# Another order of first loads, half turns of late x tiles, selection transfers in four column parts, and a two-tile down step first

**Profiler page.** One profiled execution on the slowest core, in us unless ns is written; L12 is line 12 of the kernel. 1 busy time (PEld: TensorE's weight loads), 2 busy tenths in 40 slices (PEclk: granted clock), 3 DMA queues, 4 the chain that ended last, 5 costly groups with the idle time before them and its releaser, 6 DMA issues.

```text
span 4196.3 us, 45887 instructions; the slowest of 8 cores (4138.3 to 4196.3 us)
## 1 busy us (share of the span) xinstructions
PE 4104.6 (98%) x19008; PEld 1862.8 (44%) x19008; DVE 1571.9 (37%) x1670; ACT 732.7 (17%) x667; POOL 341.4 (8%) x609
## 2 busy tenths in 40 slices
PE   6999999999999989899999999999999999999999
PEld 3444444444444434344444444444444444444444
DVE  4100000000006977989980897888501101100110
ACT  2200000000002466589830000000000000000000
POOL 1000000000000101000110000000000000000000
PEclk9999999999999889899999999999999999999999
DMA  9345545445448476776766766666766656655664
GB/s 231 76 91 95 100 92 96 88 97 100 91 92 205 85 184 157 196 191 147 179 123 153 150 142 126 141 134 136 158 139 141 134 101 120 141 108 105 139 125 93
DMA packets 219246, 545.76 MB, mean 130 GB/s; under 512 B 19872, under 2 KB 87456, under 8 KB 214944
## 3 DMA queue, kind: packets, MB, share of 16 engines
q0 software_dynamic: 87120, 323.11, 45.0%
q1 hardware_dynamic: 67408, 125.84, 8.9%
q10 hardware_dynamic: 64512, 93.88, 6.9%
HBM read 751.52 MB, written 97.52 MB: 202 GB/s over the span
## 4 chain that ended last, share of the span: by engine, by line
PE 95%; DMA 4%; DVE 0%; issue 0%; ACT 0%; ACTq 0%; POOL 0%; DVEq 0%; POOLq 0%
PE q L413 95%; DMA z_scr<-zst 2%; DMA wst<-wbF 1%; DMA wsx<-wgF 0%; DMA xb<-x 0%; DVE lns L738 0%; PE q L438 0%; ACT xT L616 0%; ACTq L582 0%; ACT stg L565 0%; DVE xn L759 0%; ACTq L570 0%; ACT zst L579 0%; DVE zb L989 0%; DVE pT L968 0%
## 5 line engine op out<-in xcount | busy, mean ns | idle before, releaser
L413 PE MATMUL q<-wst,xT 128*128 128x512 f16 (+1 forms) x7264 | 1615.6, 385 | 45.0 <-ACT zst L579 33.6
L413 PE MATMUL q<-xT,wst 128*128 128x512 f16 x5504 | 1188.1, 379 | 0.0
L413 PEld LDWEIGHTS q<-wst,xT 128*128 128x128 f16 x7264 | 720.0, 99 | 926.3 <-issue 164.0
L413 PEld LDWEIGHTS q<-xT,wst 128*128 128x128 f16 x5504 | 538.6, 98 | 649.4
L413 PE MATMUL q<-wst,pT 128*128 128x512 f16 x3200 | 701.1, 379 | 1.3 <-DVE pT L968 1.3
L413 PEld LDWEIGHTS q<-wst,pT 128*128 128x128 f16 x3200 | 313.0, 98 | 379.1 <-issue 1.8
L858 DVE SCALAR_TENSOR_TENSOR junkD<-sel,mid,junkD 128x5504 f16<-128x5504 f16 x80 | 476.1, 5952 | 8.7 <-DVE junkD L855 0.5
L590 ACT ACTIVATE junkA<-sel,mid 128x5504 int8<-128x5504 f16 x96 | 468.7, 4882 | 42.5 <-issue 19.4
L413 PE MATMUL q<-wst,pTx 128*128 128x512 f16 x2048 | 461.6, 379 | 0.0
L770 DVE TENSOR_REDUCE mx<-g 128x8 f32<-128x64 f32 x1 | 0.2, 220 | 1130.4 <-ACT h L561 1130.4
L413 PEld LDWEIGHTS q<-wst,pTx 128*128 128x128 f16 x2048 | 200.4, 98 | 241.6
(11 more groups left out here) (78 smaller groups left out, 777.5 us busy)
## 6 DMA issues: line engine op xcount, KB each, us to landing
wst<-wuF POOLq DMA_DIRECT2D x172, 512.0 KB, 6.3
wst<-wdF POOLq DMA_DIRECT2D x168, 512.0 KB, 5.1
wst<-wgF POOLq DMA_DIRECT2D x155, 512.0 KB, 8.4
wst<-wbF POOLq DMA_DIRECT2D x64, 512.0 KB, 8.5
sel<-s_scr SPq DMA_DIRECT2D x8, 2752.0 KB, 25.3
msk<-s_scr SPq DMA_DIRECT2D x8, 2752.0 KB, 21.5
ms_scr<-msk SPq DMA_DIRECT2D x8, 2752.0 KB, 12.2
s_scr<-stg ACTq DMA_DIRECT2D x168, 128.0 KB, 4.6
```

The source lines that it names most:

```text
L413: ins = tensor.matmul(out, lhsT, rhs, start=start, stop=stop)
```

**Timings so far.**

| what | us |
|---|---|
| timed runs, two | 4324.88 and 4757.4 |
| profiled execution, its own time | 4197.89 |
| its span, slowest core (core 0) | 4196.3 |
| spans of the other seven cores | 4138.3 to 4176.7 |
| TensorE busy | 4104.6 (98%) |
| VectorE busy | 1571.9 (37%) |
| ScalarE busy | 732.7 (17%) |

**Reference program.**

```python
# x: (2, 4096, 4096) float32, 8192 tokens of 4096
xn = _layernorm(x, axis=-1)

# first branch: gated MLP of inner width 11008, half of the gate values set to 0 per token
s = silu(einsum('bsh,ih->bsi', xn, w_gate))
k = int(0.5 * I)
_, idx = top_k(-abs(s), k)          # the k smallest magnitudes of each token
s = s with those positions set to 0.0
s = s * einsum('bsh,ih->bsi', xn, w_up)
attn = einsum('bsi,hi->bsh', s, w_down)

# second branch: base layer (4096 x 4096) and 8 experts of rank 16
base = einsum('bsd,od->bso', xn, W_base) + b_base
gate = softmax(xf @ W_gate.T)
thr = sigmoid(xf @ W_thr + b_thr[0]) * 0.125
w = max(gate - thr, 0), normalised to sum 1 per token (0 if none is left)
h = einsum('nd,erd->ner', xf, A_w)
moe = einsum('ner,ne,eor->no', h, w, B_w) * 2.0

y = x + attn + base + moe
```

**Patch.** Items keep their order, but the x tiles stand elsewhere among them: x0, then items 0 and 1, x1, items 2 to 7, x2 and x3, and so on. Each x tile is loaded as two column halves with a semaphore each, and the statistics of a half start when that half is there. Tiles 5, 6 and 7 are turned in two halves (two PSUM banks' worth each) between the matmul groups. Every `sel`, `msk` and `ms_scr` transfer is issued as four transfers of 2752 columns. In the down stage the two-tile item is the first of a column, no longer the last.

```diff
-DSUBS = [(k, min(4, IT - k)) for k in range(0, IT, 4)]
+DSUBS = [(0, 2)] + [(k, 4) for k in range(2, IT, 4)]
...
 STEPS = [0, 1, [(0, 0), (1, 0)], 2, [(2, 0)], 3, [(3, 0)],
-         [(0, 1), (1, 1), (2, 1), (3, 1)], 5, [(4, 0)], [(4, 1)], 6, [(5, 0)], [(5, 1)],
-         7, [(6, 0)], [(6, 1)], [(7, 0)], [(7, 1)]]
+         [(0, 1), (1, 1), (2, 1), (3, 1)], [(4, 0)], (5, 0), [(4, 1)], (5, 1),
+         [(5, 0)], (6, 0), [(5, 1)], (6, 1), [(6, 0)], (7, 0), [(6, 1)], (7, 1),
+         [(7, 0)], [(7, 1)]]
...
-X_AT = {0: (0, 1), 3: (2,), 6: (3,), 11: (4,), 14: (5,), 16: (6,), 19: (7,)}
+X_AT = {0: (0,), 2: (1,), 8: (2, 3), 12: (4,), 16: (5,), 17: (6,), 19: (7,)}
...
     def n_ld(t):
-        return 16 * (t // 2 + 1 if t % 2 == 0 else t // 4 + 1)
+        return 64 * (t // 2 + 1 if t % 2 == 0 else t // 4 + 1)
...
-        dX = [sem("dX0"), sem("dX1")]
+        dX = [[sem(f"dX{i}{h}") for h in range(2)] for i in range(2)]
...
             def ld_sel(t):
                 sync.wait_ge(dSS[t], 16 * NW)
                 b = sel_of(t)
-                sync.dma_start(out=sel[b][:, :], in_=s_h[t, :, :]
-                               ).then_inc(dLD[b], 16)
+                for q in range(4):
+                    c = slice(q * (I // 4), (q + 1) * (I // 4))
+                    sync.dma_start(out=sel[b][:, c], in_=s_h[t, :, c]).then_inc(dLD[b], 16)
...
-                sync.dma_start(out=msk[:, :], in_=s_h[t, :, :]).then_inc(dLM, 16)
+                for q in range(4):
+                    c = slice(q * (I // 4), (q + 1) * (I // 4))
+                    sync.dma_start(out=msk[:, c], in_=s_h[t, :, c]).then_inc(dLM, 16)
...
-                sync.dma_start(out=ms_h[t * 128:(t + 1) * 128, :], in_=msk[:, :]
-                               ).then_inc(dMS, 16)
+                for q in range(4):
+                    c = slice(q * (I // 4), (q + 1) * (I // 4))
+                    sync.dma_start(out=ms_h[t * 128:(t + 1) * 128, c], in_=msk[:, c]
+                                   ).then_inc(dMS, 16)
...
-                    gpsimd.dma_start(out=xb[t % 2][:, :],
-                                     in_=x_h[t * 128:(t + 1) * 128, :]
-                                     ).then_inc(dX[t % 2], 16)
+                    for h in range(2):
+                        gpsimd.dma_start(
+                            out=xb[t % 2][:, h * 2048:(h + 1) * 2048],
+                            in_=x_h[t * 128:(t + 1) * 128, h * 2048:(h + 1) * 2048]
+                        ).then_inc(dX[t % 2][h], 16)
...
-            def turn(t):
+            def turn(t, fills=range(4)):
                 tensor.wait_ge(vXN, t + 1)
                 banks = T_BANK[t]
-                for f in range(4):
+                for f in fills:
...
-                if not isinstance(grp, list):
+                if isinstance(grp, int):
                     turn(grp)
+                    continue
+                if isinstance(grp, tuple):
+                    turn(grp[0], range(2 * grp[1], 2 * grp[1] + 2))
                     continue
...
             for e in range(4, 8):
                 gate(e)
+            gate(8)
+            turned(5, range(2))
             scalar.preload_act_table(AT.Sqrt)
-            turned(5)
             rstd(6)
             scalar.preload_act_table(AT.Silu)
-            gate(8)
             gate(9)
-            turned(6)
+            turned(5, range(2, 4))
             scalar.preload_act_table(AT.Sqrt)
             rstd(7)
             scalar.preload_act_table(AT.Silu)
-            gate(10)
-            gate(11)
-            turned(7)
-            for e in range(12, 16):
-                gate(e)
+            for t in (6, 7):
+                for h in range(2):
+                    gate(2 * t - 2 + h)
+                    turned(t, range(2 * h, 2 * h + 2))
+            gate(14)
+            gate(15)
...
-                vector.wait_ge(dX[t % 2], 16 * (t // 2 + 1))
                 for q in range(8):
+                    if q % 4 == 0:
+                        vector.wait_ge(dX[t % 2][q // 4], 16 * (t // 2 + 1))
                     di(vector.bn_stats(L[:, 6 * q:6 * q + 6],
                                        xb[t % 2][:, 512 * q:512 * (q + 1)]))
```

More of the change, by code:

```diff
@@ L302, in _ @@
                 if k + 1 < NM:
-                    sync.wait_ge(dMS, 16 * (k + 1))
+                    sync.wait_ge(dMS, 64 * (k + 1))
                     ld_msk(MORD[k + 1])
-            sync.wait_ge(dMS, 16 * NM)
+            sync.wait_ge(dMS, 64 * NM)
             sync.wait_ge(pG, NEB)
@@ L610, in count, with turned @@
                 count_half(n, 1)
-            def turned(t):
-                for f in range(4):
+            def turned(t, fills=range(4)):
+                for f in fills:
                     scalar.wait_ge(pTR, 4 * t + f + 1)
@@ L888, in mask @@
                 dw()
-                vector.wait_ge(dLM, 16 * (MORD.index(t) + 1))
+                vector.wait_ge(dLM, 64 * (MORD.index(t) + 1))
                 vector.tensor_tensor(out=msk[:, :], in0=msk[:, :], in1=S[:, :],
```

**Forecast.** The prediction took the kernel as bound by TensorE, busy 98% of the profiled execution. 4198 us less 11 (front), 8 (base) and 1 (down) gives 4178; about 4 us go back, so 4182 us, range 4130 to 4300.

**Outcome.** The kernel now needs 0.55% less time.

The changed kernel takes 4202.54 us (median of 43 timed executions, lowest 4153.11) where the kernel before takes 4234.66 us (41 executions, lowest 4179.51). The ratio is 0.9945, 95% interval 0.9922 to 0.9969: about 0.55% less. The two medians alone would give 0.9924; they include executions in which a whole die ran at a lower clock, which the ratio leaves out.

A forecast was written before the change was run, and what follows sets the result against it.

The forecast's parts named there:

- 4198 - 11 - 8 - 1 gives 4178: Whole kernel: 11 us from the front, 8 from base and 1 from down off 4198 us; about 4 us go back, so 4182.
- Front: Front, TensorE's waits: 4 us won from the start, 3 from the weight wait, 4 from the late copies, 11 us in sum.
- Base stage: Base stage, 33.6 us of waits for copies held up by stores: finer pieces let small stores in sooner, 8 us won.
- Down stage: End of the down stage: ending with four-matmul steps, which outlast the 680 ns adds, shortens the last drain by 1 to 2 us.
- The rival: Base stage: finer pieces delay weight loads and z stores, both 30 us stalls double; with lower clock 4290 us; slower by over 2%: 0.06.

**Why the prediction was right in direction and wrong in its terms.**

The main cause of the 0.55%: the four column parts of the selection transfers make a late TensorE cheap. When TensorE falls some 30 us behind the selection inside the base stage, base copies and their stores to `z_scr` fall under the 2.75 MB selection transfers; a store then takes 30 to 35 us, and TensorE waits 38 to 49 us for its banks. (A core that is late from the front on brings its selection along and pays nothing extra: four such cores before took 1670.5 to 1687.6 us, with no such wait.) With 27.3 us of extra matmuls at the start of the base stage, the base and up stages took 1738.1 us with whole transfers and 1700.6 us with four parts. In the profiles of kernels without added matmuls, what makes it late is a stretch of some 160 us at a granted clock of 0.81, 30 us of work: four cores with whole transfers that had it from 1334 us on took 1717.1 to 1736.0 us, four with parts that had it from 1386 us on 1689.8 to 1695.6 us, and cores without it 1679.0 us before and 1679.1 us after the change. That the clock by itself costs only its 30 us, two cores show that had whole transfers and the stretch from 1697 us on: 31.5 us more than their neighbours, and no wait for a bank. In timed executions below 4260 us, 17 of 26 before lie at 4216 us or above, and five of 30 after. That this mechanism is what moved them is inferred from the profiles: no execution of before that took 4216 us or more was profiled.

How the 0.55% divides between a cheaper stretch and fewer of them is not measured, but the clocks speak for cheaper. With the parts alone, the four cores with a stretch in the front and another in the base stage ended at 4179.1 to 4186.4 us, at mean clocks of 0.981 to 0.983; with whole transfers the stages of such a core add up to an estimated 4225 us. Of the changed kernel's 30 executions 22 hold a core at a mean clock of 0.983 or less, and 17 of these 22 took 4204 us or less. Of 17 executions of before whose clocks are on record, those run beside the kernel with the parts alone, nine hold such a core, and all nine took 4221 us or more. The match is loose, since half clock behind waits lowers the mean as well.

What stays open is why the timed runs of the two halves of the change show no gain: the parts alone gave a ratio of 0.9999 (interval 0.9952 to 1.0047), the rest of the change alone 1.0016 (0.9962 to 1.0070). That the two need one another is not shown; the intervals are as wide as the effect. The chip matters too: on the one that ran the two kernels with added matmuls, before took 4149 to 4153 us in five of its nine executions below 4260 us, and there little is to be won.

Point by point:

- **"4198 - 11 - 8 - 1 gives 4178", from the profiled execution.** The first step that failed was the starting point. The profiled 4197.89 us was one of the shorter executions of before, whose median is 4234.66 us. The 4182 us forecast, read as 0.4% off the profiled one, is near the 0.55% measured; read against the median it says 1.2%, double what happened. The measured 4202.54 us lies inside the range of 4130 to 4300 us.
- **Front: 4 us from the start, 3 from a weight wait, 4 from late copies.** All of it failed; 0 us were measured. The first base result comes at 1265.7 to 1268.8 us before and 1265.5 to 1269.3 us after. TensorE's first turn did start earlier (19.64 for 21.92 us), and the 6.9 us weight wait did go, but the third x tile took its place: the chain shows it landing 29.5 us after its issue, and its group starts at 62.68 us, before at 62.91 us. The DMA engines are 97 to 99% busy for the first 120 us in both kernels, so a new order only chooses which tile is late. The late copies gave 6.8 us back at 114 us and took 7.6 us in three waits of 2.53 us, since the second half of each late tile is turned right before the group that reads it. With the new x order and the loads in halves alone, the base stage began 1 us earlier on the mean.
- **Base stage: a quarter of 33.6 us of waits, 8 us on the slowest core.** The mechanism, small stores and weights getting between finer pieces, is right, and its size was misjudged both ways. On a core that is on time it is 0: base is 11 us shorter (504.3 to 493.3 us), and the up stage 11 us longer (1174.7 to 1185.8 us), part of it a wait of up to 12.8 us for masks. On a core that is made late inside the base stage it is 37 us (1738.1 to 1700.6 us). The step that failed was to take the 33.6 us as a fixed cost of core 0; that core ran for 160 us at a clock of 0.81 shortly before, and the sum did not look at the clock at all. The selection paid: VectorE's wait for `sel` loads went from 39 to 65 us before to 67 to 106 us after.
- **Down stage: 1 to 2 us from a shorter drain.** The drain did shrink: the last adds end 1.9 us after TensorE before (core 0) and 0.8 us after it in the changed kernel. But waits for `wdF` grow from at most 1.9 us to as much as 5.5 us, and to 14.5 us with the selection transfers whole. The down stage took 1194.3 us before, 1195.1 us after, 1201.5 us with everything but the parts, and 1198.1 us with this step and the added matmuls in the base stage. Put first, the short step leaves the third weight item of a column 10.5 us to land (48 matmuls) instead of some 14 us (64 matmuls). Not shown is why the four parts make this loss smaller.
- **The rival, both 30 us z stores doubled by the finer pieces, 4290 us.** It did not come: the longest single wait for `zst` fell from 9.2 to 4.8 us (5.7 us with the parts alone on a core with the 0.81 stretch), and no z store of the changed kernel took over 31.5 us, where whole transfers show up to 46.7 us.

The Trainium skill, "DMA: Bandwidth & Descriptors", section "Queues, rings and completion order", says that each DMA engine goes round-robin between the queues it has work for and changes only at the end of a packet. By that rule a queue of large packets gets a large share. The runs agree in order: with the 22,016 bytes of a row in one, four and eight parts the longest z store took 20.5 to 46.7, 23.1 to 31.5 and 17.5 to 23.4 us by core, and the base stage 496 to 513, 487 to 506 and 467 to 472 us on cores with no lowered clock in it.

**What to carry to other kernels.**

Before you price a wait on the slowest core, look at the granted clock of the 200 us ahead of it, and at the same stage on the other cores: a wait that stands on the two slowed cores only is the price of being late, and the median execution may pay it more often than the profiled one. Cutting a large background transfer into pieces hands its share of the DMA engines to the small ones; follow what then comes late (here the last mask, 44 us) to the place where it meets the critical engine. Where the queues are full, reordering loads moves a wait; compare the end of the stage, not the wait that went.

**What the runs showed of the hardware.**

- The stretch at 0.81 comes on two, four or all eight cores, starts within 1 us on the two cores of a pair, and lasts 160 to 164 us in the base stage. In each such case there, a fall to 0.5 for 3 to 10 us began 7 to 14 us earlier (1320 to 1323, then 1334 us; 1374 to 1379, then 1386; 1684 to 1689, then 1697); on core 0 of before that fall followed a 5.8 us wait of TensorE. The fall is not enough by itself: with the four parts alone all eight cores fell to 0.5 between 1373 and 1379 us, and only four went on to the stretch. That it has a part in it is not shown.
- The Trainium skill, "TensorE: Matmul & The Clock Gate", section "Seeing it yourself", has this clock as a peak-current limit on a whole die, held while the load lasts, and advises to budget 1.95 GHz for dense matmuls on all cores. One timed execution of before, of 4996.11 us, agrees: the four cores of one die had a mean clock of 0.812 to 0.813, those of the other 0.987 to 0.995. The profiled executions differ: TensorE is 98% busy, yet the mean clock of a core is 0.98 to 0.997, and in the base stage 0.81 leaves after 160 to 164 us on two cores of a die while the other two do not have it there.
- 27.3 us of matmuls added in the base stage cost 59 us with selection rows of 22,016 bytes in one piece, and 15 to 22 us with the rows in four: the size of somebody else's transfers sets the price.
